# Criss-cross attention kernel: a block's three scales from one matmul and a product, and the next maximum taken ahead of the last values' low half

## The chip, the cores and the metric

The kernel runs on one core of a Trainium2 chip; the chip's other cores do nothing. The metric is the device time of one execution in microseconds. Before the change the median of three runs is 4491.33 us (4490.31 to 4500.2).

The engines of the core are named as in the profile: PE is TensorE (PEld its weight loads), DVE is VectorE, ACT is ScalarE, POOL is GpSimd, SP is SyncE, which here only issues DMAs. An engine with a q behind its name is its sequencer.

## The reference

The input x has 8 images of 512 channels and 96 x 96 pixels. For each image:

```
q = wq x + bq      (64 channels)      k = wk x + bk   (64)      v = wv x + bv   (512)
e_row[i, y, x] = q[:, y, x] . k[:, y, i]
e_col[i, y, x] = q[:, y, x] . k[:, i, x]         with -1e30 where i == y
attn = softmax over the 192 entries [e_row, e_col]
out[:, y, x] = sum_i attn_row[i, y, x] v[:, y, i] + sum_i attn_col[i, y, x] v[:, i, x]
result = gamma * out + x
```

## The kernel before

**Numbers.** The f32 operands of the large matmuls are split into a high and a low f16 half, and three products stand for one f32 product: high by high, high by low, low by high. So that the halves keep their bits, x is scaled by a power of two that belongs to its *block*: four image rows of all 512 channels (`NB` = 24 blocks an image, each 128 partitions x 4 chunks x 384 pixels, 768 KB). A block's scale comes from its largest absolute value, in these steps:

- `block_amax` (DVE, L601): reduces the block in `x_ring` to one value per partition, `x_amax`.
- `turn_amax` (PE, L801): transposes the 128 values into one row of PSUM.
- `block_powers` (DVE, L606, L608, L610): the maximum of that row; its exponent bits into `pow_row`, the reciprocal power into `inv1`.
- `spread_scale` (PE, L805 to L807): three f32 matmuls of a row of 128 constants with one value spread the three scales over the partitions: X_SCALE x inverse power (for splitting x), and the power times the factor of the values' and of the qk weights (for unscaling). The constant rows `c_u` and `c_qk` hold the weights' factors.
- `block_scale` (DVE, L615): copies the three columns from PSUM into `sc_tab`.
- `split_hi` (ACT, L453) and `split_lo` (DVE, L619): the two halves `xh` and `xl`.

**Stages.** `project(m, b, parts)` is the body for block b of image m, written once for each engine, so that the order on each engine's queue is fixed by the order of the calls. It projects q and k (`project_qk`, 12 matmuls of 384 columns, L814), three times 128 pixels of v (`project_v`, 12 matmuls of 512 columns each, L822), and the energies of the block's rows (`row_energies`, L833). v is stored to DRAM as high and low halves: `value_hi` on ACT (L480), then `value_lo` on DVE (L626), then the store by SP (L269). `row_max` on DVE (L633) and `row_exps` on ACT (L473) make the exponentials of a block's rows at the start of the next block; SP stores them (L274).

While image m is projected, image m - 1 is averaged with its weights: `step(k, g, row, j)` on PE (L856) multiplies one group of four columns or rows of v (loaded by SP into one of four `v_slot` buffers, L282) with the attention weights, for channel chunk g. An image has 4 chunks x (24 column steps + 24 row steps). Blocks take them so: for each chunk two *column blocks* with 12 steps each (blocks 0, 1, 6, 7, 12, 13, 18, 19) and four *row blocks* with 6 steps each. `quarters` deals a block's steps into four parts, 3+3+3+3 or 2+1+2+1. A step's result lies in one of three PSUM banks. Column steps are evicted in turn by ACT (L489) and DVE (L649) into `kept`; row steps are added to `kept` by DVE (L643). After that POOL adds the residual (L419), which SP loads (L291), and SP stores the output (L295). `chunk_stored` makes ACT and DVE wait, ahead of the first column eviction of a chunk, until the outputs of the chunk before are stored.

The first image is projected with no steps beside it. Between images stands `weights`: column energies, softmax factors and transposes, in which PE, ACT, DVE and POOL hand small tiles to each other. After the last image there is `weights` and then steps alone.

**Order on the queues in one block.** On DVE: `row_max(b - 1)`, `block_powers(b + 1)`, part 0; `value_lo` 0, `block_scale(b + 1)`, part 1; `value_lo` 1, part 2, `split_lo(b + 1)`; `value_lo` 2, part 3; `block_amax(b + 2)`. On PE:

```
            def project(m, b, parts):
                project_qk(m, b)
                if b + 1 < NB:
                    turn_amax(m, b + 1)
                for q, part in enumerate(parts):
                    if q > 0:
                        project_v(m, b, q - 1)
                    if q == 3:
                        row_energies(m, b)
                    if q == 1 and b + 1 < NB:
                        spread_scale(m, b + 1)
                    for s in part:
                        step(*s)
```

`project_qk(b)` waits for `xl` of the block, `turn_amax` for `x_amax`, `project_v` for the `value_lo` two before. On ACT: the load of x block b + 2 (L447), `row_exps(b - 1)`, `keep_qk(b)` (L460, L463), then `value_hi` 0, part 1, `split_hi(b + 1)`, `value_hi` 1 and 2 with their parts. On SP: the store of the exponentials of b - 1, then the steps' loads and stores part by part, each part's `store_v` behind it; it waits in this order.

## Time and profile before

| | |
|---|---|
| median of 3 runs | 4491.33 us |
| profiled execution | 4499.01 us, span 4497.2 us |
| PE busy | 3921.9 us (87%) |
| DVE busy | 2569.5 us (57%) |
| ACT busy | 1888.6 us (42%) |
| POOL busy | 1335.9 us (30%) |
| granted TensorE clock, mean | 0.857 |
| DMA | 971.36 MB, mean 216 GB/s |
| issues of one row block, KB each | `v_slot` 6 x 192, residual 6 x 192, output 6 x 192, v store 3 x 256, x 768, exponentials 144 |

The span is the profiler's, from the first to the last instruction; the profiled execution's own time is 1.8 us more. Busy shares are means over stages: the first image's projection (about 35 to 325 us), then seven times `weights` (about 130 us) and an interleaved image (about 410 us), then `weights` and 24 x 8 steps alone (about 4100 to 4497 us). Matmul records overlap, since matmuls are pipelined; the distance between two starts, not a record's length, tells what one takes of PE. The chain of waits is followed back from the last instruction and gives each stretch of time to what was being waited for.

### The profile page before, as it was taken

The page shows a single profiled execution, that of the slowest core. Times are in us where ns is not written, and L with a number is a line of the kernel's source. Part 1 is how long each engine was busy: PE and PEld are TensorE (multiplying, and loading weights), DVE is VectorE, ACT ScalarE, POOL GpSimd, SP SyncE. Part 2 cuts the span into 40 slices and gives each one's busy share as a digit, 9 for nine tenths or more (in the row PEclk, how much of TensorE's full clock was granted, in tenths as well). Part 3 has the DMA queues.
Part 4 walks back from the last instruction along what each step waited for, and adds up shares of the span by engine and source line. Part 5 has one row for each costly group of instructions (what it writes and reads, how often), then busy time and mean ns, then how long its engine had stood idle before and what let it go on. Part 6 is the DMA issues. An engine that isn't in the chain of part 4 may idle for free.

```text
span 4497.2 us, 103217 instructions
## 1 busy us (share of the span) xinstructions
PE 3921.9 (87%) x33838; PEld 2558.1 (57%) x33838; DVE 2569.5 (57%) x4190; ACT 1888.6 (42%) x4339; POOL 1335.9 (30%) x1358
## 2 busy tenths in 40 slices
PE   7997999979998799987999789987999979998766
PEld 3555555655555555565555555555555555556565
DVE  4555665655656566565665656556556555666433
ACT  3544444444443444444444444444444444443321
POOL 0004222332224322242222422225222342224424
PEclk9995999869997799968999589995999869997555
DMA  4541888628985488945999279881888728895589
GB/s 122 145 132 49 271 272 277 209 87 270 281 272 176 121 274 271 289 124 176 285 283 279 72 233 286 268 263 42 274 269 278 221 79 276 269 278 169 155 257 285
DMA packets 1064986, 971.36 MB, mean 216 GB/s; under 512 B 68048, under 2 KB 990160, under 8 KB 1064400
## 3 DMA queue, kind: packets, MB, share of 16 engines
q1 hardware_dynamic: 963024, 813.17, 59.1%
q10 hardware_dynamic: 101376, 151.01, 11.0%
q8 instruction: 291, 4.77, 0.4%
q14 instruction: 295, 2.42, 0.2%
HBM read 633.61 MB, written 330.30 MB: 214 GB/s over the span
## 4 chain that ended last, share of the span: by engine, by line
PE 44%; DMA 22%; DVE 10%; POOL 7%; issue 6%; SPq 6%; ACT 3%; POOLq 0%; DVEq 0%; ACTq 0%
PE bank L822 20%; PE bank L856 11%; DMA res<-in_x 9%; PE bank L885 7%; DMA v_slot<-v_dram 6%; DVE x_amax L601 5%; DMA row_st<-row_exp_dram 4%; POOL kept L397 3%; DMA out<-kept 3%; PE bank L881 2%; POOL res L408 2%; POOL kept L419 2%; ACT row_st L473 2%; PE bank L833 2%; SPq L295 2%
## 5 line engine op out<-in xcount | busy, mean ns | idle before, releaser
L419 POOL TENSOR_TENSOR kept<-res,kept 128x384 f32<-128x384 f32 x768 | 857.1, 1120 | 2364.9 <-DMA res<-in_x 2180.5
L626 DVE SCALAR_TENSOR_TENSOR v_st<-bank,v_st 128x512 f16<-128x512 f32 x576 | 398.0, 691 | 1079.6 <-ACT v_st L480 1074.5
L822 PE MATMUL bank<-wv_hi,xh 128*128 128x512 f16 x2304 | 886.2, 385 | 0.0
L822 PE MATMUL bank<-wv_lo,xh 128*128 128x512 f16 x2304 | 882.6, 383 | 0.0
L822 PE MATMUL bank<-wv_hi,xl 128*128 128x512 f16 x2304 | 881.2, 382 | 0.0
L480 ACT ACTIVATE v_st<-bank 128x512 f16<-128x512 f32 x576 | 345.1, 599 | 819.5 <-PE bank L822 818.9
L856 PE MATMUL bank<-roww_hi,v_slot 96*128 96x96 f16 x6144 | 531.1, 215 | 76.5 <-DMA v_slot<-v_dram 63.7
L856 PE MATMUL bank<-colw_hi,v_slot 96*128 96x96 f16 x6144 | 490.3, 216 | 112.2 <-ACT kept L489 62.4
L489 ACT ACTIVATE kept<-bank,gbv,u_col 128x384 f32<-128x384 f32 x384 | 373.7, 1004 | 420.7 <-DMA out<-kept 220.1
L643 DVE SCALAR_TENSOR_TENSOR kept<-bank,u_row,kept 128x384 f32<-128x384 f32 x768 | 452.2, 612 | 134.8 <-PE bank L856 115.1
L856 PEld LDWEIGHTS bank<-colw_hi,v_slot 96*128 96x128 f16 x6144 | 442.7, 104 | 141.6 <-ACT kept L489 69.4
L856 PEld LDWEIGHTS bank<-roww_hi,v_slot 96*128 96x128 f16 x6144 | 447.2, 102 | 132.3 <-issue 60.2
L649 DVE TENSOR_SCALAR kept<-bank,u_col,gbv 128x384 f32<-128x384 f32 x384 | 355.6, 932 | 263.2 <-DMA out<-kept 147.1
L473 ACT ACTIVATE row_st<-bank,stats 96x96 f32<-96x96 f32 x768 | 248.9, 330 | 599.6 <-DVE stats L633 599.6
L856 PE MATMUL bank<-roww_lo,v_slot 96*128 96x96 f16 x3072 | 475.4, 215 | 0.0
L856 PE MATMUL bank<-colw_lo,v_slot 96*128 96x96 f16 x3072 | 461.1, 216 | 0.0
L822 PEld LDWEIGHTS bank<-wv_hi,xl 128*128 128x128 f16 x2304 | 226.6, 98 | 280.7 <-issue 13.0
L619 DVE SCALAR_TENSOR_TENSOR xl<-x_ring,sc_tab,xh 128x1536 f16<-128x1536 f32 x192 | 379.2, 1975 | 1.6 <-ACT xh L453 1.6
L453 ACT ACTIVATE xh<-x_ring,sc_tab 128x1536 f16<-128x1536 f32 x192 | 300.1, 1563 | 118.3 <-DVE sc_tab L615 118.3
L822 PEld LDWEIGHTS bank<-wv_hi,xh 128*128 128x128 f16 x2304 | 227.5, 99 | 214.5 <-issue 11.4
L822 PEld LDWEIGHTS bank<-wv_lo,xh 128*128 128x128 f16 x2304 | 228.4, 99 | 212.8 <-issue 9.3
L601 DVE TENSOR_REDUCE x_amax<-x_ring 128x1 f32<-128x1536 f32 x192 | 333.6, 1738 | 5.0 <-DMA x_ring<-in_x 5.0
(115 smaller groups left out, 5779.6 us busy)
## 6 DMA issues: line engine op xcount, KB each, us to landing
v_slot<-v_dram SPq DMA_DIRECT2D x1536, 192.0 KB, 4.3
x_ring<-in_x ACTq DMA_DIRECT2D x192, 768.0 KB, 7.3
v_dram<-v_st SPq DMA_DIRECT2D x576, 256.0 KB, 5.1
res<-in_x SPq DMA_DIRECT2D x768, 192.0 KB, 5.0
out<-kept SPq DMA_DIRECT2D x768, 192.0 KB, 4.9
row_exp_dram<-row_st SPq DMA_DIRECT2D x192, 144.0 KB, 4.7
row_st<-row_exp_dram SPq DMA_DIRECT2D x192, 144.0 KB, 2.2
x_ring<-in_wvT SPq DMA_DIRECT2D x1, 1024.0 KB, 5.6
```

Of the source, the lines that this page charges most:

```text
L419: pool.tensor_tensor(kept[:, j * BL:(j + 1) * BL], res[:, j % RR, :], kept[:, j * BL:(j + 1) * BL], ALU.add).then_inc(s_out, 1)
L473: last = act.activation(row_st[:, b % 2, r * S:(r + 1) * S], er_ps[:, r * S:(r + 1) * S], ACT.Exp, bias=row_nmax[:, at:at + 1], accum_out= ...
L480: act.activation(v_st[:, j, :, 0, :], v_ps[(b * GR + j) % 2].rearrange("p (g c) -> p g c", g=CH), ACT.Copy, scale=1.0 / P_SCALE).then_inc( ...
L489: act.activation(kept_by_col[:, j * L:(j + 1) * L, :], b_ps[j % 3].rearrange("p (l n) -> p l n", l=L), ACT.Identity, scale=u_col[:, 0:1], ...
L601: dve.tensor_reduce(x_amax[:, b % 2:b % 2 + 1], x_ring[:, b % XR, :], AX.X, ALU.max, apply_absolute_value=True).then_inc(s_amax, 1)
L619: dve.scalar_tensor_tensor(out=xl[:, b % 2, :, :].rearrange("p c n -> p (c n)"), in0=x_ring[:, b % XR, :], scalar=sc_tab[:, b, 0:1], in1=x ...
L626: dve.scalar_tensor_tensor(out=v_st[:, j, :, 1, :], in0=v_ps[(b * GR + j) % 2].rearrange("p (g c) -> p g c", g=CH), scalar=1.0 / P_SCALE, ...
L643: dve.scalar_tensor_tensor(out=kept[:, at], in0=b_ps[j % 3], scalar=u_row[:, j:j + 1], in1=kept[:, at], op0=ALU.mult, op1=ALU.add).then_in ...
L649: dve.tensor_scalar(kept_by_col[:, j * L:(j + 1) * L, :], b_ps[j % 3].rearrange("p (l n) -> p l n", l=L), u_col[:, 0:1], gbv[:, g:g + 1], ...
L822: last = pe.matmul(v_ps[(b * GR + j) % 2], v[:, b % 2, c, j * P:(j + 1) * P], w[:, c, :], start=c == 0 and i == 0, stop=c == CH - 1 and i ...
L856: last = pe.matmul(b_ps[j % 3][:, r * S:(r + 1) * S], v[:, r, half, :], a[:, j * L + r, :], start=i == 0, stop=i == 2)
L885: last = pe.matmul(e_ps[i % 4][:, line], qk_col[i % 2][0:CQ, line], k_col[i % 2][:, line], start=False, stop=r == L - 1)
```

## The change

The spreading becomes one matmul. `block_powers` writes three neighbouring values for each block into `pow_tab`: the inverse power and twice the power. `spread_scale` multiplies a row of ones with them, and `block_scale` multiplies the three columns with `sc_unit`, which holds X_SCALE and the two weight factors on every partition and is made once in the setup, by one more matmul there. `pow_row` is now a strided view of `pow_tab`. The constant rows `c_u` and `c_qk` are gone, `c_x` moves into a corner of `res`. And `block_amax(b + 2)` moves from the end of DVE's block to the start of its fourth round (q = 3), ahead of `value_lo` 2 and part 3.

```diff
@@ -93,12 +93,14 @@
         w_amax = sb("w_amax", [P, 2], F32)
         w_scale = sb("w_scale", [P, 2], F32)
         x_amax = sb("x_amax", [P, 2], F32)
-        const_row = sb("const_row", [1, 3, P], F32)
-        c_x, c_u, c_qk = (const_row[:, i, :] for i in range(3))
+        const_row = sb("const_row", [1, 1, P], F32)
+        c_one = const_row[:, 0, :]
+        sc_unit = sb("sc_unit", [P, 3], F32)
         tiny = sb("tiny", [1, 16], F32)
-        amax1, inv1, pmax1, pinv1 = (tiny[:, i:i + 1] for i in range(4))
-        w_pow, w_inv = tiny[:, 4:6], tiny[:, 6:8]
-        pow_row = sb("pow_row", [1, NB], F32)
+        amax1, _, pmax1, pinv1 = (tiny[:, i:i + 1] for i in range(4))
+        w_pow, w_inv, unit_row = tiny[:, 4:6], tiny[:, 6:8], tiny[:, 9:12]
+        pow_tab = sb("pow_tab", [1, NB, 3], F32)
+        pow_row = pow_tab[:, :, 1]
         sc_tab = sb("sc_tab", [P, NB, 3], F32)
         u_row = sb("u_row", [P, NB], F32)
         u_col = sb("u_col", [P, 1], F32)
@@ -135,7 +137,7 @@
         g_row = res[0:1, 2, 0:S].rearrange("p (b l) -> p b l", l=L)
         row_factor, col_factor = res[0:S, 3, 0:S], res[0:S, 3, S:2 * S]
         joint, col_sumT = res[0:S, 3, 2 * S:3 * S], res[0:S, 3, 3 * S:4 * S]
-        c_v, c_one = res[0:1, 0, 0:P], res[0:1, 0, P:2 * P]
+        c_v, c_x = res[0:1, 0, 0:P], res[0:1, 0, P:2 * P]
         one = tiny[:, 8:9]
 
         bank = [ctx.enter_context(nc.psum_tensor(f"bank{i}", [P, 512], F32)) for i in range(8)]
@@ -150,7 +152,7 @@
         sc_ps = bank[4][:, SC_AT:SC_AT + 3]
         stat_ps = bank[4][0:S, 0:2 * S]
         w_ps = bank[5][0:1, 0:2 * P]
-        ws_ps = bank[6][:, 0:2]
+        ws_ps = bank[6][:, 0:5]
         factor_ps = bank[0][0:S, 0:S]
         g_ps = bank[0][0:S, S:S + 1]
         b_ps = [bank[5 + i][:, 0:BL] for i in range(3)]
@@ -368,6 +370,7 @@
             pool.memset(c_v, V_SCALE).then_inc(s_rows, 1)
             pool.memset(c_one, 1.0).then_inc(s_rows, 1)
             pool.memset(one, 1.0).then_inc(s_rows, 1)
+            pool.memset(unit_row[:, 0:1], X_SCALE).then_inc(s_rows, 1)
             pool.wait_ge(s_id0, 3)
             pool.affine_select(out=ident[:, :], in_=ident[:, :], compare_op=ALU.not_equal, fill=1.0, base=0,
                                pattern=[[-1, P]], channel_multiplier=1).then_inc(s_id, 1)
@@ -580,13 +583,14 @@
             first(dve.tensor_scalar(w_inv.bitcast(U32), w_pow.bitcast(U32), EXPONENT, EXPONENT, ALU.bitwise_xor,
                                     ALU.bitwise_and))
             first(dve.tensor_scalar(w_pow.bitcast(U32), w_pow.bitcast(U32), EXPONENT, None, ALU.bitwise_and))
-            dve.wait_ge(s_rows, 4)
-            dve.tensor_scalar(c_u, c_one, w_pow[:, 0:1], 0.25 / (X_SCALE * V_SCALE), ALU.mult,
+            dve.wait_ge(s_rows, 5)
+            dve.tensor_scalar(unit_row[:, 1:2], w_pow[:, 0:1], 0.25 / (X_SCALE * V_SCALE), None,
                               ALU.mult).then_inc(s_wpow, 1)
-            dve.tensor_scalar(c_qk, c_one, w_pow[:, 1:2], 0.25 / (X_SCALE * QK_SCALE), ALU.mult,
+            dve.tensor_scalar(unit_row[:, 2:3], w_pow[:, 1:2], 0.25 / (X_SCALE * QK_SCALE), None,
                               ALU.mult).then_inc(s_wpow, 1)
             dve.wait_ge(s_wsp, 1)
-            dve.tensor_copy(w_scale[:, :], ws_ps).then_inc(s_wset, 1)
+            first(dve.tensor_copy(sc_unit[:, :], ws_ps[:, 2:5]))
+            dve.tensor_copy(w_scale[:, :], ws_ps[:, 0:2]).then_inc(s_wset, 1)
             dve.wait_ge(s_wset, 1)
             dve.wait_ge(s_whi, 2)
             dve.scalar_tensor_tensor(out=wv_lo[:, :, :].rearrange("p c n -> p (c n)"), in0=gw,
@@ -605,14 +609,14 @@
                 dve.wait_ge(s_t1, m * NB + (b + 1))
                 dve.tensor_reduce(amax1, amax_tiny_ps, AX.X, ALU.max).then_inc(s_m1, 1)
                 dve.wait_ge(s_m1, m * NB + (b + 1))
-                dve.tensor_scalar(pow_row[:, b:b + 1].bitcast(U32), amax1.bitcast(U32), EXPONENT, None,
-                                  ALU.bitwise_and).then_inc(s_pw, 1)
-                dve.tensor_scalar(inv1.bitcast(U32), amax1.bitcast(U32), EXPONENT, EXPONENT,
+                dve.tensor_scalar(pow_tab[:, b, 1:3].bitcast(U32), amax1.bitcast(U32).to_broadcast([1, 2]), EXPONENT,
+                                  None, ALU.bitwise_and).then_inc(s_pw, 1)
+                dve.tensor_scalar(pow_tab[:, b, 0:1].bitcast(U32), amax1.bitcast(U32), EXPONENT, EXPONENT,
                                   ALU.bitwise_xor, ALU.bitwise_and).then_inc(s_pw, 1)
 
             def block_scale(m, b):
                 dve.wait_ge(s_t2, m * NB + (b + 1))
-                dve.tensor_copy(sc_tab[:, b, :], sc_ps).then_inc(s_sc, 1)
+                dve.tensor_tensor(sc_tab[:, b, :], sc_ps, sc_unit[:, :], ALU.mult).then_inc(s_sc, 1)
 
             def split_lo(m, b):
                 dve.wait_ge(s_xh, m * NB + (b + 1))
@@ -656,6 +660,8 @@
                 if b + 1 < NB:
                     block_powers(m, b + 1)
                 for q, part in enumerate(parts):
+                    if q == 3 and b + 2 < NB:
+                        block_amax(m, b + 2)
                     if q > 0:
                         value_lo(m, b, q - 1)
                     if q == 1 and b + 1 < NB:
@@ -664,8 +670,6 @@
                         step(*s)
                     if q == 2 and b + 1 < NB:
                         split_lo(m, b + 1)
-                if b + 2 < NB:
-                    block_amax(m, b + 2)
                 if b == NB - 1:
                     row_max(m, b)
 
@@ -722,12 +726,12 @@
                 dve.wait_ge(s_rsum, k * (CH * NB) + SEED)
                 dve.tensor_copy(u_row[:, :], sc_tab[:, :, 1]).then_inc(s_u, 1)
                 dve.tensor_reduce(u_col[:, 0:1], sc_tab[:, :, 1], AX.X, ALU.max).then_inc(s_u, 1)
-                dve.tensor_reduce(pmax1, pow_row[:, :], AX.X, ALU.max).then_inc(s_grow, 1)
+                dve.tensor_reduce(pmax1, pow_row, AX.X, ALU.max).then_inc(s_grow, 1)
                 dve.wait_ge(s_grow, 3 * k + 1)
                 dve.tensor_scalar(pinv1.bitcast(U32), pmax1.bitcast(U32), EXPONENT, EXPONENT,
                                   ALU.bitwise_xor, ALU.bitwise_and).then_inc(s_grow, 1)
                 dve.wait_ge(s_grow, 3 * k + 2)
-                dve.tensor_scalar(g_row, pow_row[:, :].unsqueeze(2).to_broadcast([1, NB, L]), pinv1, 0.5,
+                dve.tensor_scalar(g_row, pow_row.unsqueeze(2).to_broadcast([1, NB, L]), pinv1, 0.5,
                                   ALU.mult, ALU.mult).then_inc(s_grow, 1)
 
                 dve.wait_ge(s_fexp, 2 * k + 2)
@@ -788,13 +792,14 @@
         def _(pe):
             pe.sem_inc(s_bmm, SEED)
             pe.wait_ge(s_id, 3)
-            pe.wait_ge(s_rows, 4)
+            pe.wait_ge(s_rows, 5)
             pe.wait_ge(s_wmax, 2)
             pe.transpose(w_ps[:, 0:P], w_amax[:, 0:1], ident[:, :])
             pe.transpose(w_ps[:, P:2 * P], w_amax[:, 1:2], ident[:, :]).then_inc(s_wT, 1)
             pe.wait_ge(s_wpow, 2)
             pe.matmul(ws_ps[:, 0:1], c_v, w_inv[:, 0:1], start=True, stop=True)
-            pe.matmul(ws_ps[:, 1:2], c_x, w_inv[:, 1:2], start=True, stop=True).then_inc(s_wsp, 1)
+            pe.matmul(ws_ps[:, 1:2], c_x, w_inv[:, 1:2], start=True, stop=True)
+            pe.matmul(ws_ps[:, 2:5], c_one, unit_row, start=True, stop=True).then_inc(s_wsp, 1)
 
             def turn_amax(m, b):
                 pe.wait_ge(s_amax, m * NB + (b + 1))
@@ -802,9 +807,7 @@
 
             def spread_scale(m, b):
                 pe.wait_ge(s_pw, m * (2 * NB) + 2 * (b + 1))
-                pe.matmul(sc_ps[:, 0:1], c_x, inv1, start=True, stop=True)
-                pe.matmul(sc_ps[:, 1:2], c_u, pow_row[:, b:b + 1], start=True, stop=True)
-                pe.matmul(sc_ps[:, 2:3], c_qk, pow_row[:, b:b + 1], start=True, stop=True).then_inc(s_t2, 1)
+                pe.matmul(sc_ps, c_one, pow_tab[:, b, :], start=True, stop=True).then_inc(s_t2, 1)
 
             def project_qk(m, b):
                 pe.wait_ge(s_xl, m * NB + (b + 1))
```

## Rows read from the trace of the kernel before

**Rows 1.** The page: chain by line; the maximum (columns: busy, mean ns, idle before).

```profile
PE bank L822 20%; PE bank L856 11%; DMA res<-in_x 9%; PE bank L885 7%; DMA v_slot<-v_dram 6%; DVE x_amax L601 5%; DMA row_st<-row_exp_dram 4%; POOL kept L397 3%; DMA out<-kept 3%; PE bank L881 2%; POOL res L408 2%; POOL kept L419 2%; ACT row_st L473 2%; PE bank L833 2%; SPq L295 2%
...
L601 DVE TENSOR_REDUCE x_amax<-x_ring 128x1 f32<-128x1536 f32 x192 | 333.6, 1738 | 5.0 <-DMA x_ring<-in_x 5.0
```

**Rows 2.** Waits of PE: line, releaser, us in total, times, longest.

```profile
PE bank L856 <- DMA v_slot<-v_dram: 109.7, 161, 2.6
PE bank L801 <- DVE x_amax L601: 94.9, 177, 12.7
```

**Rows 3.** Timeline, first image: start, us, engine, line, operation, idle before and releaser.

```profile
301.37 0.33 PE L814 MATMUL bank<-xl,wqk_hi 128*128 128x384 f16 x1
...
301.87 0.27 PE L801 MATMUL bank<-ident,x_amax 128*1 128x128 f32 x1 [0.17 <-DVE x_amax L601]
...
304.35 0.38 PE L822 MATMUL bank<-wv_hi,xl 128*128 128x512 f16 x1
...
304.66 0.38 PE L805 MATMUL bank<-tiny,const_row 1*128 1x1 f32 x2
...
305.12 0.36 PE L807 MATMUL bank<-pow_row,const_row 1*128 1x1 f32 x2
...
305.41 0.39 PE L822 MATMUL bank<-wv_hi,xh 128*128 128x512 f16 x1
```

**Rows 4.** The same stretch, VectorE and ScalarE.

```profile
299.46 0.69 DVE L626 SCALAR_TENSOR_TENSOR v_st<-bank,v_st 128x512 f16<-128x512 f32 x1 [0.17 <-ACT v_st L480]
...
301.73 0.54 DVE L633 TENSOR_REDUCE stats<-bank 96x4 f32<-96x384 f32 x1
...
308.21 0.60 ACT L480 ACTIVATE v_st<-bank 128x512 f16<-128x512 f32 x1 [0.24 <-PE bank L822]
...
309.45 1.81 DVE L619 SCALAR_TENSOR_TENSOR xl<-x_ring,sc_tab,xh 128x1536 f16<-128x1536 f32 x1
```

**Rows 5.** Timeline behind a column block, second image with interleaved steps.

```profile
1002.68 0.27 PE L801 MATMUL bank<-ident,x_amax 128*1 128x128 f32 x1 [0.65 <-DVE x_amax L601]
```

**Rows 6.** Timeline of a row block and the next one's start.

```profile
1065.64 0.38 PE L822 MATMUL bank<-wv_hi,xh 128*128 128x512 f16 x1
...
1067.10 2.19 DVE L619 SCALAR_TENSOR_TENSOR xl<-x_ring,sc_tab,xh 128x1536 f16<-128x1536 f32 x1
...
1069.22 0.68 DVE L626 SCALAR_TENSOR_TENSOR v_st<-bank,v_st 128x512 f16<-128x512 f32 x1
...
1070.43 1.74 DVE L601 TENSOR_REDUCE x_amax<-x_ring 128x1 f32<-128x1536 f32 x1
...
1072.09 0.55 DVE L633 TENSOR_REDUCE stats<-bank 96x4 f32<-96x384 f32 x1
...
1072.23 0.27 PE L801 MATMUL bank<-ident,x_amax 128*1 128x128 f32 x1 [0.42 <-DVE x_amax L601]
```

**Rows 7.** Timeline of SP in that row block and behind it.

```profile
1059.45 0.35 SPq L282 DMA_DIRECT2D v_slot<-v_dram  x1
...
1074.30 0.37 SPq L274 DMA_DIRECT2D row_exp_dram<-row_st  x1
1074.97 0.35 SPq L282 DMA_DIRECT2D v_slot<-v_dram  x1
```

**Rows 8.** Line L282 on SP, 1056 to 1066 us: issue to landing.

```profile
DMA to landing us min/median/max: 4.7/5.6/5.7
```

**Rows 9.** Stretches: row stage with projection, without it; busy, clock, DMA share, GB/s.

```profile
1027.00:1096.00 69.00, 63.86 (x571) 38.60 (x569) 40.40 (x65) 26.75 (x64) 26.58 (x24) 1.00 1.03 326
4312.00:4356.00 44.00, 27.37 (x302) 22.85 (x301) 14.38 (x24) 0.00 (x0) 23.85 (x24) 0.54 1.08 318
```

**Rows 10.** Timeline at a chunk's boundary: eviction, addition, first column eviction.

```profile
1085.28 0.62 DVE L643 SCALAR_TENSOR_TENSOR kept<-bank,u_row,kept 128x384 f32<-128x384 f32 x1
...
1087.35 0.99 POOL L419 TENSOR_TENSOR kept<-res,kept 128x384 f32<-128x384 f32 x1 [1.25 <-DMA res<-in_x]
...
1094.95 1.77 ACT L489 ACTIVATE kept<-bank,gbv,u_col 128x384 f32<-128x384 f32 x2 [4.26 <-DMA out<-kept]
```

## Prediction

> **What bounds the kernel now.** I read the chain of waits on the page first. It names the projection matmul L822 most (20% of the span), but `DVE x_amax L601` holds 5%: the reduction that looks for a block's maximum, 1738 ns each, stands on the chain although VectorE is busy 57% of the time [rows 1]. Next I read the list of waits with PE as the engine: 94.9 us of PE's idle time, 177 times, ended with that reduction; 109.7 us, 161 times, ended with the landing of a `v_slot` load [rows 2]. Between these waits PE runs matmul behind matmul, so in the stages with projection PE's own work plus a short wait per block is the bound, and in `weights` and behind the last projection it is GpSimd and DMA, which the change doesn't touch.
>
> The wait has one form. PE's order in a block is the 12 qk matmuls, then `turn_amax` of the block after next; VectorE's order ends the block before with `value_lo` 2, the last evictions, and only then the maximum. So PE is through the qk matmuls before the maximum is there. In the first image it takes 0.50 us from the last qk matmul's start to the transpose's start, of which the trace calls 0.17 idle [rows 3]. Behind a column block the idle time is 0.65 [rows 5], behind a row block 0.42 [rows 6]; with the same 0.33 in front, that is 0.98 and 0.75 us. Without a wait the same turn from an f16 matmul to an f32 one is 0.31 us behind 512 columns (304.35 to 304.66) [rows 3]; behind 384 columns I estimate 0.25. The excess is 0.25, 0.73 and 0.50 us.
>
> **The change, part by part.** (1) `spread_scale` loses two of three f32 products. The three follow at 304.66, (304.90), 305.12, and the next matmul is at 305.41 [rows 3]: two of them are 305.12 - 304.66 = 0.46 us of PE, on PE's path in every block with projection. There are 24 such products per image; the one for block 0 of a later image lies among transposes that wait for GpSimd and is worth nothing.
>
> (2) The maximum is taken ahead of `value_lo` 2. It needs its x block earlier, by about 1.5 us; VectorE has waited for x once in 192 times (5.0 us, the first) [rows 1], so no wait arises. PE's excess above goes wholly if nothing else is late: the transpose could then start as soon as PE is there. What is pushed back by up to 1.74 us [rows 6] is `value_lo` 2, behind it the last part's evictions, and behind these SP's `store_v` 2 and GpSimd's addition of one row step. `row_max` is not pushed back: it stands behind the same four pieces in either order. PE does not meet the late ones at once: the bank that `value_lo` 2 frees is next written by the second projection of the next block, and a step needs the eviction three steps back.
>
> (3) `block_scale` becomes a product of 128x3 instead of a copy, 0.15 us as it is; `block_powers` writes two elements instead of one (0.14 us). The product is not in the trace; bounds from nothing to 0.1 us per block. In the first image it would be on the path (below): 0 to 2 us, I take 0.5. In other blocks PE hides it. (4) Setup: one tiny memset, one matmul and one copy more, two rows of 128 less; under 0.5 us either way, taken as 0. (5) The smaller constant row moves all later tiles by some 800 bytes per partition; nothing in the trace prices that, and I take 0 with no side preferred.
>
> *First image.* PE would need 0.25 + 0.46 = 0.71 us less per block. But VectorE and ScalarE are late next. Their loop is one serial chain: from `value_lo` 2 over the maximum to `row_max` 2.27 us; from there over the exponentials, the kept qk, `value_hi`, `value_lo`, the scale, the split to 308.21, 6.48 us less the 0.24 that it waits for PE; 1.24 to the low split's start; 1.81 for the low split [rows 4]. Sum 11.56 us. With the two waits in it, 0.24 and 0.17, it is today's block of 11.97. So a block gives 0.41 us, not 0.71; 22 blocks, 9 us, less 0.5.
>
> *Column blocks (images 1 to 7).* Block 0 saves the 0.46. The second of each pair (blocks 1, 7, 13, 19) would save 0.73 + 0.46 = 1.19. `row_max` comes about 1 us earlier there too, since VectorE no longer idles ahead of `value_lo` 2, so SP gets past the store of the exponentials sooner and its `v_slot` loads keep up; I take 1.0 each. The first of a pair at a chunk's boundary (6, 12, 18) saves nothing: it stands still until the last rows of the chunk before are stored [rows 10].
>
> *Row blocks.* PE would save 0.50 + 0.46 = 0.96. Here something else is late next, and it is nearly late today. A load issued at 1059.45 [rows 7] lands, by the median, 5.6 us later [rows 8], at 1065.05, and its step (the second of the third part) ends on PE where the projection matmul of 1065.64 starts [rows 6], so it began 0.5 us ahead of that, at 1065.1. SP issues that load only behind the store of the exponentials, which wait for `row_max`. The loop: load 5.6, the step 0.5, its eviction 0.8, low split 2.1, maximum with `value_lo` and one eviction 2.87, from `row_max` to the load's issue 1074.97 - 1072.09 = 2.88 [rows 6 to 8]; sum 14.75 against 15.52 now (1059.45 to 1074.97). That allows 0.77. The DMA engines allow less: their share is 1.03 in a row stage now; in a row stage without projection, where nothing but DMA holds the steps, it is 1.08 [rows 9]. 15.52 x 1.03 / 1.08 = 14.8, so 0.7 at most, and ahead of that limit landings get longer, which lengthens the loop one for one. Bounds 0 and 0.96; I take 0.45, in the middle, for 15 row blocks of an image (2 to 5, 8 to 11, 14 to 17, 20 to 22).
>
> The Trainium skill ("DMA: Bandwidth & Descriptors", section "Where 436 GB/s comes from") puts HBM traffic of one core at about 358 GB/s, and with the other core idle at up to 425 for large copies. A row block moves 5.26 MB by the page's issue sizes, which is 14.7 us at the first figure and 12.4 at the second; by the first the row blocks would give up to 0.8 us and the sum would be some 37 us lower, by the second DMA is no bound at all. The windows here show 326 GB/s in the row stage and 318 GB/s where DMA alone binds [rows 9], which speaks against the second.
>
> *The chunk's tail.* The last row step's eviction at a boundary is pushed back: 1085.28 now [rows 10], about 1.5 us later against its block. GpSimd adds it at 1087.35, since it waits for the residual's load; the slack is 2.07 - 0.62 - 0.2 = 1.2 us. So between 0.3 and 1.5 us reaches the store and the 4.26 us wait behind it [rows 10]; I take 0.5, three boundaries per image (the fourth has no maximum in its block).
>
> *Sum.* An image of 1 to 7: 0.46 + 4 x 1.0 + 15 x 0.45 - 3 x 0.5 = 9.7; seven, 68. First image 8.5 to 9. Together 77 us, from the profiled execution's 4499.0 to 4422. That execution is 7.7 us above the median of the runs shown (4491.3), so the median should come to 4414.
>
> **Rivals.** *A: PE is the bound throughout.* Landings don't lengthen and PE's saving is kept: 0.46 + 4 x 1.19 + 15 x 0.96 = 19.6 per image, 137 for seven, less the tails (up to 11), plus 9: 135, so 4356. For it: row blocks of exactly PE's length are the rule. Against: the load that lands 0.05 us ahead of its step [rows 6 to 8]. *B: the row stage is bound by DMA or by SP's loop already.* Row blocks give 0 to 0.15 and the tails cost 0.8: 0.46 + 4.0 + 1.5 - 2.4 = 3.6 per image, 25 for seven, 34 with the first: 4457. For it: share 1.03, the 161 waits for `v_slot` [rows 2]. *C: slower.* One mechanism: the pushed-back eviction of a block's last row step holds GpSimd's addition, the addition holds SP (which waits for it in order ahead of the next store and residual load), and SP holds the `v_slot` loads behind. It decides once that addition is later than SP's turn at it. The eviction lies between 1069.9 and 1070.43 [rows 6]; 1.5 us later, and 1.2 us for the hand-over and the addition, is 1073.1, and SP is not past the store of the exponentials before 1074.30 [rows 7], so 1.2 us are left. Then a row block costs 0.5 us more instead of less (1.5 pushed back, 0.96 gained on PE but not usable), and the tail 1.5: 0.46 + 4.0 - 7.5 - 4.5 = -7.5 per image, 53 for seven, less 9: 4535. *D: no change beyond noise.* Row blocks 0, tails 1.5, columns held by their loads at half: 4491. The change does what it says, I see no way in which it would not.
>
> **How the numbers follow.** My case 0.58 (4390 to 4440), A 0.15, B 0.14, D 0.05, C 0.08. Faster by over 0.2% (9 us, about what a measurement of this kernel can tell) is my case, A and B: 0.87; within it 0.05; slower 0.08. The predicted time is my case's. The range reaches from near A, with part of its row blocks' gain (4358), to B (4462); with that it leaves C, D and the extremes of A and B out.
>
> **What would show it.** PE's waits for `x_amax` should go from 94.9 us to nearly nothing, and the distance from last qk matmul to transpose to 0.25; the spreading to one pair of records, 0.23 to 0.3 us; a block of the first image to 11.5 or 11.6 us, with PE now waiting for the low split's `xl`; a row block to about 15.0, with PE's wait for `v_slot` up from 109.7 us (towards 150 to 200) in the second step of a block's third part; VectorE's idle time ahead of `value_lo` 2 gone. PE's wait behind the boundary's store should be as long as before or somewhat longer. I am wrong if row blocks stay at 15.4 or more, or if they fall to 14.5, or if SP is seen waiting for GpSimd's addition.

## The result, and the profile after

After the change the median is 4466.55 us (4458.35 to 4490.41, eight runs), beside 4495.93 us before (4486.21 to 4500.2, eight runs). The ratio is 0.9944, 95% interval [0.9925, 0.9963]: faster by 0.56%, or some 25 to 29 us where 77 were forecast. The profiled execution took 4467.22 us, its span is 31.8 us shorter. The time lies 4.6 us above the range.

The page after, span, engines, clock and the `v_slot` loads; then its chain by line, which answers to the first row of [rows 1]:

```profile
span 4465.4 us, 101687 instructions
...
PE 3864.7 (87%) x33072; PEld 2512.5 (56%) x33072; DVE 2578.9 (58%) x4191; ACT 1892.9 (42%) x4339; POOL 1346.3 (30%) x1359
...
PEclk9995999769996799958999599985999869997555
...
v_slot<-v_dram SPq DMA_DIRECT2D x1536, 192.0 KB, 4.6
```

```profile
DMA res<-in_x 11%; PE bank L825 10%; DMA v_slot<-v_dram 10%; PE bank L859 8%; PE bank L888 7%; DMA row_st<-row_exp_dram 4%; DVE xl L623 3%; POOL kept L400 3%; POOL kept L422 3%; DMA out<-kept 3%; SPq L297 2%; ACT row_st L476 2%; PE bank L817 2%; PE bank L884 2%; POOL res L411 2%
```

The maximum is gone from the chain; the projection matmul (L822 before, L825 now) fell from 20% to 10%, the `v_slot` load rose from 6% to 10%. PE's waits (line, releaser, us in total, times, longest) answer to [rows 2]:

```profile
PE bank L859 <- DMA v_slot<-v_dram: 194.4, 246, 2.2
...
PE bank L859 <- ACT kept L492: 72.8, 24, 4.2
...
PE bank L859 <- DVE kept L647: 20.4, 27, 1.5
...
PE bank L806 <- DVE x_amax L605: 13.5, 1, 13.5
```

The waits for the maximum went as forecast, from 94.9 us to one of 13.5 us at the start: 81.4 us less. The waits for `v_slot` rose from 109.7 us to 194.4, 161 times to 246: 84.7 us more. So the wait changed its name and kept its length; over the span PE's idle time even rose, from 575 to 601 us. What the kernel gained is work of PE, 57 us less of it (3921.9 to 3864.7). All of the rise lies in the interleaved images (47.5 to 139.3 us); behind the last projection the loads cost as before (62.1 and 55.1 us).

To see where, I put the distances between the first qk matmuls of neighbouring blocks side by side, as means over images 1 to 7 in us (from the starts in each profiled trace):

| kernel | first image, a block | block 0 | 1, 7, 13, 19 | 6, 12, 18 | 2, 8, 14, 20 | 3, 9, 15, 21 | 4, 10, 16, 22 | 5, 11, 17 |
|---|---|---|---|---|---|---|---|---|
| before | 11.97 | 19.68 | 19.98 | 22.99 | 15.54 | 15.56 | 15.64 | 16.04 |
| after | 11.34 | 19.06 | 20.76 | 22.66 | 15.32 | 14.89 | 15.15 | 16.32 |
| scales only | 11.53 | 19.31 | 20.16 | 22.57 | 15.36 | 15.34 | 15.48 | 15.98 |
| maximum only | 11.64 | 19.60 | 21.48 | 22.98 | 15.03 | 15.07 | 15.96 | 15.65 |
| before, ring of 6 | 11.97 | 19.57 | 18.58 | 24.73 | 15.52 | 15.40 | 15.41 | 15.41 |
| after, ring of 6 | 11.34 | 19.32 | 17.52 | 26.45 | 14.27 | 14.27 | 14.40 | 15.29 |
| after, idle matmuls | 11.34 | 18.90 | 20.11 | 22.31 | 15.30 | 14.72 | 15.31 | 15.65 |

The first image gave 13.7 us (277.0 to 263.3 from its first block to its last). The seven interleaved images gave 22.0 (2825.7 to 2803.7). The stages outside them took some 4 us more, which leaves the 31.8. The second column blocks, which were to give 1.0 us each, take 0.78 more.

The stretches of such blocks show what they have in common (columns: stretch, its length, busy time of PE, PEld, DVE, ACT, POOL with counts, granted clock, DMA share, GB/s). Before, three of 28:

```profile
1108.40:1128.10 19.70, 18.17 (x212) 12.22 (x210) 11.64 (x17) 11.32 (x21) 0.00 (x0) 1.00 0.69 208
1650.60:1670.90 20.30, 18.26 (x211) 12.20 (x209) 11.61 (x17) 11.30 (x21) 0.00 (x0) 1.00 0.69 203
2834.80:2856.30 21.50, 19.73 (x212) 13.28 (x210) 11.65 (x17) 11.30 (x21) 0.00 (x0) 0.92 0.63 192
```

After, three of 28:

```profile
1515.80:1535.90 20.10, 17.79 (x208) 11.91 (x206) 11.46 (x17) 11.54 (x21) 0.00 (x0) 1.00 0.67 205
1081.80:1103.10 21.30, 19.25 (x209) 12.99 (x207) 11.43 (x17) 11.55 (x21) 0.00 (x0) 0.92 0.64 193
3126.80:3149.70 22.90, 20.52 (x207) 13.24 (x205) 11.48 (x17) 11.49 (x21) 0.00 (x0) 0.85 0.60 180
```

Such a block comes in kinds. At the full clock it took 19.74 us on average before (25 of 28) and 19.56 after (13 of 28). Where the granted clock stood at its lower level (1.2 GHz) for a part of it, a *half-rate stretch*, so that the block's mean is 0.92 or 0.85, it took 21.96 before (3 of 28) and 21.8 after (15 of 28). The change made the slow kind frequent, and even the fast kind gained only 0.18 us. Over the seven images together, the share of the clock not granted is worth 59.6 us before and 109.2 us after (stretches at half rate, half their length counted). The granted clock of the span went from 0.857 to 0.841. In the second column blocks PE's waits come to 45.4 us before (18.2 for the maximum, 27.2 for loads, one load wait in each block at least) and 54.3 after, all for loads; the clock not granted to 5.1 and 34.1 us. Per block that is 0.3 us more of waiting and 1.0 more for the clock, less 0.46 for the two products: 0.9, beside the 0.78 measured.

The blocks 5, 11 and 17 tell the same. Before, none of 21 had a half-rate stretch. After, 15 of 21 have none and take 15.45 us, which is 0.59 less than before; six have one and take 18.52. Each of these six waits 1.9 to 2.2 us for the load of the second step of its third part, the step that the prediction had named.

The waits in the first of the three stretches after the change stand close together, PE's timeline with the idle time in brackets:

```profile
1519.47 0.20 PE L859 MATMUL bank<-colw_hi,v_slot 96*128 96x96 f16 x1 [0.43 <-DMA v_slot<-v_dram]
...
1523.92 0.20 PE L859 MATMUL bank<-colw_hi,v_slot 96*128 96x96 f16 x1 [0.88 <-DMA v_slot<-v_dram]
...
1525.60 0.22 PE L859 MATMUL bank<-colw_hi,v_slot 96*128 96x96 f16 x1 [1.01 <-DMA v_slot<-v_dram]
```

Steps 14, 15 and 16 wait for their loads, 2.32 us together; before, the same block of the same image held one wait for the maximum (0.65 us) and one for a load (1.50 us).

SP's own waits show what became of the loads. SP's wait for the exponentials fell from 281.5 to 114.8 us, and the load of column step 16 is issued 1.8 us behind the start of step 12 instead of 2.6. But it lands after 5.4 us instead of 4.0 (medians over images 1 to 7), so that it arrives 7.2 us behind that start and not 6.5.

The first image, timeline after, answers to [rows 3, 4]:

```profile
263.74 1.75 DVE L605 TENSOR_REDUCE x_amax<-x_ring 128x1 f32<-128x1536 f32 x1
...
265.68 0.33 PE L817 MATMUL bank<-xl,wqk_hi 128*128 128x384 f16 x1
...
265.84 0.27 PE L806 MATMUL bank<-ident,x_amax 128*1 128x128 f32 x1
...
266.00 0.55 DVE L637 TENSOR_REDUCE stats<-bank 96x4 f32<-96x384 f32 x1
...
268.63 0.38 PE L810 MATMUL bank<-pow_tab,const_row 1*128 1x3 f32 x2
...
268.94 0.39 PE L825 MATMUL bank<-wv_hi,xh 128*128 128x512 f16 x1
...
272.15 0.58 ACT L483 ACTIVATE v_st<-bank 128x512 f16<-128x512 f32 x1
...
272.76 0.69 DVE L630 SCALAR_TENSOR_TENSOR v_st<-bank,v_st 128x512 f16<-128x512 f32 x1 [2.13 <-ACT v_st L483]
...
273.37 1.81 DVE L623 SCALAR_TENSOR_TENSOR xl<-x_ring,sc_tab,xh 128x1536 f16<-128x1536 f32 x1
...
275.10 1.75 DVE L605 TENSOR_REDUCE x_amax<-x_ring 128x1 f32<-128x1536 f32 x1
...
275.24 0.34 PE L817 MATMUL bank<-xh,wqk_hi 128*128 128x384 f16 x1
```

The transpose now follows the last qk matmul by 0.16 us (0.50 before). One pair of records, 268.63 to 268.94, stands for the spreading. The low split ends at 275.18 and the next block's first qk matmul starts at 275.24: PE waits for `xl`, as the loop of VectorE and ScalarE said. The sum of the loop is 2.26 (263.74 to 266.00) + 6.15 (to 272.15) + 1.22 + 1.73 = 11.36 us.

### The profile page after: what moved, and what is told of

The parts are those of the page before. It is cut to its first block, busy times and chain, and to the rows that moved or that the text cites. A ratio compares the mean times of both kernels' runs of the same rounds, so it can differ in the third digit from the quotient of the medians.

```text
span 4465.4 us, 101687 instructions
## 1 busy us (share of the span) xinstructions
PE 3864.7 (87%) x33072; PEld 2512.5 (56%) x33072; DVE 2578.9 (58%) x4191; ACT 1892.9 (42%) x4339; POOL 1346.3 (30%) x1359
## 4 chain that ended last, share of the span: by engine, by line
PE 31%; DMA 28%; DVE 11%; SPq 8%; issue 8%; POOL 8%; ACT 5%; POOLq 0%; DVEq 0%; ACTq 0%
DMA res<-in_x 11%; PE bank L825 10%; DMA v_slot<-v_dram 10%; PE bank L859 8%; PE bank L888 7%; DMA row_st<-row_exp_dram 4%; DVE xl L623 3%; POOL kept L400 3%; POOL kept L422 3%; DMA out<-kept 3%; SPq L297 2%; ACT row_st L476 2%; PE bank L817 2%; PE bank L884 2%; POOL res L411 2%
## 5 line engine op out<-in xcount | busy, mean ns | idle before, releaser
L422 POOL TENSOR_TENSOR kept<-res,kept 128x384 f32<-128x384 f32 x768 | 867.9, 1135 | 2337.3 <-DMA res<-in_x 2150.8
L825 PE MATMUL bank<-wv_hi,xh 128*128 128x512 f16 x2304 | 897.9, 390 | 0.0
L825 PE MATMUL bank<-wv_lo,xh 128*128 128x512 f16 x2304 | 893.8, 388 | 0.0
L825 PE MATMUL bank<-wv_hi,xl 128*128 128x512 f16 x2304 | 891.4, 387 | 0.0
L859 PE MATMUL bank<-roww_hi,v_slot 96*128 96x96 f16 x6144 | 541.1, 215 | 144.8 <-DMA v_slot<-v_dram 123.6
L859 PE MATMUL bank<-colw_hi,v_slot 96*128 96x96 f16 x6144 | 509.9, 219 | 148.0 <-ACT kept L492 72.8
L859 PEld LDWEIGHTS bank<-colw_hi,v_slot 96*128 96x128 f16 x6144 | 458.6, 106 | 183.0 <-ACT kept L492 79.1
L647 DVE SCALAR_TENSOR_TENSOR kept<-bank,u_row,kept 128x384 f32<-128x384 f32 x768 | 454.9, 609 | 159.2 <-PE bank L859 153.4
L653 DVE TENSOR_SCALAR kept<-bank,u_col,gbv 128x384 f32<-128x384 f32 x384 | 344.8, 927 | 270.4 <-DMA out<-kept 138.3
L859 PE MATMUL bank<-colw_lo,v_slot 96*128 96x96 f16 x3072 | 478.6, 219 | 0.0
L825 PEld LDWEIGHTS bank<-wv_hi,xl 128*128 128x128 f16 x2304 | 229.1, 99 | 287.9 <-issue 25.9
L825 PEld LDWEIGHTS bank<-wv_hi,xh 128*128 128x128 f16 x2304 | 230.3, 100 | 222.3 <-issue 22.4
L825 PEld LDWEIGHTS bank<-wv_lo,xh 128*128 128x128 f16 x2304 | 230.9, 100 | 218.8 <-issue 19.9
```

Of the source, the lines that this page charges most:

```text
L422: pool.tensor_tensor(kept[:, j * BL:(j + 1) * BL], res[:, j % RR, :], kept[:, j * BL:(j + 1) * BL], ALU.add).then_inc(s_out, 1)
L647: dve.scalar_tensor_tensor(out=kept[:, at], in0=b_ps[j % 3], scalar=u_row[:, j:j + 1], in1=kept[:, at], op0=ALU.mult, op1=ALU.add).then_in ...
L653: dve.tensor_scalar(kept_by_col[:, j * L:(j + 1) * L, :], b_ps[j % 3].rearrange("p (l n) -> p l n", l=L), u_col[:, 0:1], gbv[:, g:g + 1], ...
L825: last = pe.matmul(v_ps[(b * GR + j) % 2], v[:, b % 2, c, j * P:(j + 1) * P], w[:, c, :], start=c == 0 and i == 0, stop=c == CH - 1 and i ...
L859: last = pe.matmul(b_ps[j % 3][:, r * S:(r + 1) * S], v[:, r, half, :], a[:, j * L + r, :], start=i == 0, stop=i == 2)
```

## The experiments

Two theories. **Ring:** the steps are held by the four `v_slot` buffers. A buffer comes round no faster than step, issue and landing of its load; the removed wait of PE was time in which the loads landed. **Late evictions:** what the maximum pushes back, `value_lo` 2 and the last evictions, holds PE, SP or GpSimd. A third stood by, that DMA throughput binds, and a fourth, that the shifted tile addresses slow the DMAs. Each *expected* text below was written ahead of its run; times are medians, and each ratio is to the kernel before, run beside it.

### Each half alone

The scales only: the kernel after, with the maximum put back behind `value_lo` 2.

```diff
-                    if q == 3 and b + 2 < NB:
-                        block_amax(m, b + 2)
...
+                if b + 2 < NB:
+                    block_amax(m, b + 2)
```

> Only the first half of the change: one matmul and a product for the three scales; the maximum stays at the block's end. Theory (ring): the steps are held by the ring of four v_slot buffers, each of which comes round no faster than step + issue + landing (0.5 + 0.8 + 3.5 to 5.4 us), so PE's 0.46 us per block show in the first image (about -9 us) and hardly in the interleaved ones (0 to -15): 4471 to 4488 beside 4496. PE's waits for x_amax stay at 90 us or rise. Rival (late evictions): what ate the gain is the eviction and value_lo 2 pushed back by the maximum; then this half alone gives its 0.46 us in some 160 blocks and the first image, -70 to -85: about 4415. Rival (addresses): the shifted tiles slow the DMAs; then this kernel, which has them shifted too, gives no more than the first image's gain or less, and its v_slot landings are longer than before's 4.3 us median.

Measured: 4473.71 us, ratio 0.9946 [0.9923, 0.9969]. The time lies in the ring theory's range, and PE's waits for the maximum stay at 95.8 us, as it had them.

The maximum only: the kernel before, with the move of `block_amax` alone, three matmuls for the scales.

> Only the second half: the maximum ahead of value_lo 2; three matmuls for the scales and the tile addresses as before. Ring: first image -5 us (0.25 x 22), interleaved images little, -5 to -20 together, PE's wait for v_slot up from 110 us by 50 or more, x_amax waits gone: 4470 to 4488. Late evictions: no gain or a loss, 4495 or more. Addresses: the maximum's full gain, 0.50 to 0.73 us in some 130 blocks, -70 us: about 4425, and a granted clock as before.

Measured: 4496.56 us, ratio 1.0001 [0.9985, 1.0016]: worth nothing. That is above what the ring theory gave it, and is what late evictions expected. But PE's list says `v_slot`:

```profile
PE bank L856 <- DMA v_slot<-v_dram: 154.7, 200, 2.2
```

and in its table row the blocks 1, 7, 13, 19 lost 1.50 us; in 20 of the 28 the clock fell. Three of the four kinds of row block gained 0.4 to 0.5 us, but the blocks 4, 10, 16, 22 lost 0.3. The first half gained its 0.45 us a block in the first image (11.97 to 11.53) and 0.2 in row blocks, not the 0.46 that late evictions needed. The addresses are cleared: the kernel with the old ones (maximum only) has `v_slot` landings of 4.6 us like after, the one with the new ones (scales only) 4.3 like before. Between the first two theories these two runs did not decide.

### Six buffers instead of four

The same edit in the kernel after and in the kernel before; the second hunk makes room for the buffers.

```diff
-VR = 4
+VR = 6
...
-        roww_lo = sb("roww_lo", [S, S, S], F16)
+        roww_lo = colw_lo
```

> After the change, with six v_slot buffers instead of four. To make room the low halves of the row weights lie in the bytes of the column weights' low halves, so the averages over rows use wrong low halves; no instruction is left out. Ring: PE's waits for v_slot fall from 194 us to under 30, the granted clock goes back from 0.841 to 0.86 or more, and the kernel is 60 to 130 us below the next one (the kernel before with the same ring). DMA as the bound: the row stage's share stays at 1.05 to 1.1, row blocks stay near 15.2, and the distance to the next kernel is under 35 us. Late evictions: PE's waits for the evictions L647 and L653 grow and the distance is under 40 us.

Measured: 4356.83 us, ratio 0.9672 [0.9648, 0.9696].

> Before the change, with six v_slot buffers, the row weights' low halves in the column weights' bytes as in the kernel above. Ring: the waits for v_slot (110 us) and the half-rate stretches that they bring go, 60 to 110 us off: 4385 to 4435; the waits for x_amax stay at 95 us. DMA as the bound: 4470 or more.

Measured: 4447.88 us, ratio 0.9878 [0.9854, 0.9903]. So with six buffers the change is worth 91 us and not 29. PE's waits in after with the ring of six, then in before with it:

```profile
PE bank L859 <- ACT kept L492: 156.7, 24, 7.8
...
PE bank L859 <- DMA v_slot<-v_dram: 50.6, 83, 1.7
```

```profile
PE bank L856 <- ACT kept L489: 100.4, 26, 6.9
PE bank L801 <- DVE x_amax L601: 96.2, 177, 13.0
PE bank L856 <- DMA v_slot<-v_dram: 51.2, 80, 1.9
```

and a row stage of after with it, in the windows' columns:

```profile
984.80:1041.90 57.10, 57.10 (x529) 34.87 (x527) 38.43 (x64) 24.64 (x57) 22.91 (x21) 1.00 1.06 335
```

PE is busy in the whole of it, and a row block takes 14.27 us. That is what PE needs (15.4 to 15.5 less 0.96, or a little less), and under the 14.8 that I had worked out as the limit of DMA. The limit comes later, at the chunk's boundary: blocks 6, 12, 18 take 1.7 us more than in the kernel without the change, PE's wait behind the stored outputs grew from 100.4 to 156.7 us. This half-agrees with DMA as the bound: a part is given back, later. Whether the stores' transfers or GpSimd's additions ahead of them cause it is not shown; SP's wait for the additions grew too, from 143.3 to 200.6 us. Three expectations missed. PE's waits for `v_slot` in after with six buffers are 50.6 us and not under 30; but 43.8 of them stand behind the last projection, and in the interleaved images only 6.8 us are left of 139.3. Before with six buffers came out 13 us above its range. And the granted clock of after did not recover (0.842): the second column blocks have no half-rate stretch any more, but all 21 boundary blocks have one, and the clock not granted there rose from 51.2 to 93.9 us. A new wait came up as well, 22.0 us for the low split's `xl`, most of it at the boundary. Late evictions are refuted as the cause: every eviction is as late in this kernel, and PE's wait for L647 is 21.8 us, as in after (20.4, of which 2.9 in the interleaved images).

The halves with six buffers:

> The first half alone (one matmul and a product) with six v_slot buffers, the row weights' low halves in the column weights' bytes as in the two ring kernels. With the loads covered, PE's 0.46 us show in nearly every block: first image -9, some 20 blocks of each of seven images -64, less a third that the boundary takes back: 45 to 65 us below the ring kernel without the change (4448), 4383 to 4403. If the two halves' gains are not their own but depend on one another, under 25.

Measured: 4397.99 us, ratio 0.9777 [0.9750, 0.9804].

> The second half alone (the maximum ahead of value_lo 2) with six buffers. It was worth nothing with four (0.9999 to 1.0016 of before). Ring: now it removes PE's waits of 0.25 us in the first image and 0.5 to 0.73 us in 19 blocks of each later image, -75 at most, less what the boundary takes back: 35 to 60 us below 4448, 4388 to 4413. Late evictions: still nothing, 4440 or more.

Measured: 4378.09 us, ratio 0.9735 [0.9710, 0.9760]. Set against the ring kernel without the change, the scales give 50 us and the maximum 70, both together 91 (by the ratios 45, 64 and 93); that the boundary keeps the rest is likely, since its blocks take 25.52 and 25.83 us with one half and 26.45 with both. The half that was worth nothing with four buffers is the better one with six. It did better than expected by 10 us.

### Where in the ring's round

First SP's store of the exponentials goes from ahead of part 0's loads to behind them.

```diff
+                    if q == 0 and b > 0:
+                        store_row_exp(m, b - 1)
```

> After the change, with SP's store of the exponentials of the block before moved behind the first part's steps, so that the v_slot loads of these steps are not held by row_exps. If the ring's issue part is what binds (SP held by the exponentials), steps 4, 10, 16, 22 of a row stage no longer wait, row blocks go from 15.2 to 14.5, and the time from 4467 to about 4400 to 4430. If it is the landing under DMA load that binds, the loads come earlier and land as late: within 10 us of after. Late evictions: no change.

Measured: 4470.90 us, ratio 0.9935 [0.9915, 0.9956], the same as after. Column step 16's load is issued 0.8 us after step 12's start instead of 1.8, and lands after 6.1 us instead of 5.4 (medians over images 1 to 7). In the row stages too the steps 4, 10, 16 and 22 still wait for their loads; of the row blocks the first kind became 0.4 us shorter and the third 0.4 us longer. My loop through `row_max`, the exponentials and SP was a real chain of events, but shortening it makes the load take longer and arrive hardly earlier.

Then the maximum goes behind `value_lo` 2 but stays ahead of the last evictions, so that the v store is not pushed back.

```diff
                     if q > 0:
                         value_lo(m, b, q - 1)
+                    if q == 3 and b + 2 < NB:
+                        block_amax(m, b + 2)
```

> After the change, with the maximum behind value_lo 2 but ahead of the last part's evictions: SP's store of v and the PSUM bank come as early as before, the evictions are late by the maximum still. Ring: nothing of this was the limit, within 10 us of after (4457 to 4477). Late value_lo: its delay put the v store into the v_slot loads' way; then 20 us or more below after. Late evictions: as after, and PE's waits for L647 stay at 20 us.

Measured: 4475.94 us, ratio 0.9950 [0.9928, 0.9972], as after; the v store's place is no cause. PE's wait for L647 is 15.7 us, a little under the 20 expected. In the first image the block went back to 11.53 us: there the maximum no longer fills the time in which VectorE waits for `value_hi` 2.

Then ScalarE's load of x goes from the block's start to its second part.

```diff
                     if q > 0:
                         value_hi(m, b, q - 1)
+                    if q == 1 and b + XR < NB:
+                        load_x(m, b + XR)
```

> After the change, with the load of x two blocks ahead (768 KB) issued by ScalarE ahead of the second part and not at the block's start. If that load's traffic is what lengthens the landings of steps 15 to 18 in the second column block (7.2, 5.4, 5.3, 5.3 us in after), these fall to 3 us, that block from 20.8 to under 20 us, and its half-rate stretches (in 15 of 28 blocks) become rare: 4430 to 4455. If not, the time stays within 10 us or rises, where the maximum comes to wait for x. In row blocks it may move the long landing from step 3 of six to another one, no sum expected.

Measured: 4491.08 us, ratio 0.9995 [0.9965, 1.0026]. The load of x is what lengthens the landings: steps 15 to 18 of the second column block now land in 2.9 to 3.0 us, and that block takes 20.20 us, half-rate stretches in 10 of 28. But the long landings went to steps 19 to 21 (5.5 to 5.7 us instead of 2.5 to 2.8), block 0 went from 19.06 to 21.93 us, and the maximum came to wait for x. So the move cures one place and harms others, and its time says nothing on the first alone:

```profile
PE bank L859 <- DMA v_slot<-v_dram: 257.5, 320, 2.7
...
DVE x_amax L605 <- DMA x_ring<-in_x: 78.2, 70, 5.2
```

Last, how the steps are cut into four parts: six row steps as 1, 2, 1, 2 instead of 2, 1, 2, 1.

```diff
-    cuts = [(q * n + 3) // 4 for q in range(5)]
+    cuts = [(q * n + 1) // 4 for q in range(5)]
```

> After the change, with a row block's six steps dealt 1+2+1+2 and not 2+1+2+1; column blocks are as they were. Ring: the step whose load is issued behind the exponentials' store then stands behind the third projection, 2.6 us later, and no longer waits; row blocks 14.5 to 14.8 instead of 15.3, boundaries longer by part of it: 4410 to 4445. DMA as the bound: row blocks stay at 15.0 or more and the time within 10 us of after. Late evictions: two evictions instead of one stand behind the maximum, so the boundary's wait grows by 0.6 us and the time rises.

Measured: 4454.12 us, ratio 0.9906 [0.9875, 0.9937]. The row blocks 2, 8, 14, 20 take 14.29 us and 3, 9, 15, 21 take 14.73, but 4, 10, 16, 22 take 15.87. PE's waits for loads in the first of these kinds are gone (22.4 us in after, 0.3 here); in the third they rose from 20.8 to 28.5 us. The time lies 12 us below after, and 9 us above its expected range; the intervals overlap, so this gain is likely and not shown.

### The clock's part

Ahead of column steps 14, 15 and 16 of every second column block, PE gets matmuls without use, 28 in all.

```diff
+                if not row and not isinstance(k, int):
+                    for _ in range({14: 6, 15: 10, 16: 12}.get(j, 0)):
+                        pe.matmul(b_ps[j % 3][:, 0:192], wv_hi[:, 0, 0:P], wv_lo[:, 0, 0:192], start=True,
+                                  stop=True)
                 pe.wait_ge(s_vin[j % VR], k * (16 * PER_IMAGE // VR) + 16 * (used + 1))
```

> After the change, with idle matmuls on PE where it waited for v_slot in the second column block of a pair: 6, 10 and 12 of 192 columns ahead of column steps 14, 15 and 16 (0.08 us each at full clock), written to the bank that the step then overwrites; nothing of the computation is left out. Theory (half rate is a cost of its own): PE has work in place of the waits, the 15 of 28 second column blocks with half-rate stretches go to 3 or fewer, that block from 20.8 to 19.6 us, 25 to 40 us in all: 4427 to 4442 beside after's 4467. If the half-rate stretches are only a sign of the waits and cost nothing beside them, the time stays within 8 us of after; if the fillers are on the path, it rises by up to 28 x 2.2 = 62 us and steps that did not wait before become late. Late evictions: no change.

Measured: 4435.13 us, ratio 0.9869 [0.9846, 0.9892]: 784 matmuls without use (28 in each of 28 blocks) make the kernel some 31 us faster than after. None of the 28 second column blocks has a half-rate stretch, and they take 20.11 us instead of 20.76; that is 18 us of it. The clock not granted in the seven images fell from 109.2 to 60.8 us, the level of before. PE's wait for `v_slot` shrank by 56 us, since part of it is now work:

```profile
PE bank L863 <- DMA v_slot<-v_dram: 138.1, 173, 2.6
```

The block did not reach 19.6: beside the 19.56 us of a full-clock block in after, the matmuls without use cost 0.55. Over 28 blocks that is 15 us, against 34.1 us of clock given back, and the difference is the 18 us measured. Of the rest, the blocks 5, 11 and 17 give most (15.65 us instead of 16.32, half-rate stretches in 2 of 21 instead of 6); a boundary block takes 22.31 instead of 22.66. Why the blocks around became faster is not shown. The Trainium skill ("Perfetto Trace Analysis", section "Matmul Optimizations") says that the matmul engine scales power with utilization, so that matmuls should run back to back in batches. This run agrees (0 of 28 blocks instead of 15), and its fillers compute nothing. The Trainium skill ("TensorE: Matmul & The Clock Gate", section "A second HAM failure mode: psum-queue depth-cycling") tells of a kernel in which frequent short idle times between groups of matmuls made the clock swing. There the cause was another, the cycling through PSUM banks; 15 of 28 such blocks after, with waits of at most 1.8 us each, and none of 28 with the idle time filled, agree with it.

> The same idle matmuls together with the row blocks' deal of 1+2+1+2. That deal alone gave a ratio of 0.9906 to before; if the two gains stand side by side this is the fastest kernel that computes everything: 0.982 to 0.986, 4415 to 4430. If the fillers do nothing, 4450.

Measured: 4417.22 us, ratio 0.9815 [0.9790, 0.9839], within the expected times, and the fastest kernel here that leaves nothing out: 1.85% below before, where the change alone gives 0.56%.

## Why the prediction was wrong

- *The direction and the steps on PE* were right. The turn lost its excess, to 0.16 us where I took 0.25. The spreading lost its two products. Nothing waits for x.
- *First image:* the bound was named rightly, the loop of VectorE and ScalarE with PE waiting for `xl`. It gave 13.7 us and not 9. The loop measures 11.36 us where I summed 11.56: the low split to the maximum is 1.73 and not 1.81, ScalarE's part 6.15 and not 6.24. The product (0.15 us, as the copy) cost nothing.
- *Column blocks: this step failed.* It said of the `v_slot` loads that they "keep up; I take 1.0 each". They do not. Measured is +0.78 us for each of 28 blocks, 50 us off the sum of 77, nearly the whole miss. SP does get past the exponentials sooner, as the step said, but a load issued sooner lands later. I had followed the loads in a row block and found one 0.05 us ahead of its step, and had not followed them in a column block. There the trace of the kernel before had a wait for a load in every one of the 28 blocks already (27.2 us): the wait for the maximum was time in which loads landed, and without it PE waits for them instead. About 0.8 us of the 1.8 missing per block are such waits. The other 1.0 is the clock, which stood at its lower level in 15 of 28 blocks instead of 3 and has no term in my sum at all. With the wait for loads taken away (ring of six) the same blocks go from 18.58 to 17.52 us, 1.06 us, as the term had it.
- *Row blocks:* the mean of the three kinds that I can set side by side, -0.22, -0.67 and -0.49, is -0.46 for a forecast of -0.45. The blocks 5, 11 and 17 came out at +0.28: 15 of 21 gained 0.59 us, and six lost 2.5 us by a long wait and the clock, which again has no term. The signs named for the row stage came true: 14.9 to 15.3 us for most row blocks, and 194.4 us of waits for `v_slot`, in the step foretold. The limit by DMA share, 14.8 us, was wrong as a limit of a block (14.27 measured with six buffers), probably since outputs and residuals can lag until the boundary (where a block takes 26.45 us with six buffers).
- *The tail:* forecast 0.5 us longer, measured 0.33 shorter for a boundary block. The misses of the row blocks and of the tail cancel, by luck (15 us against 17).
- *The rivals:* B's time (4457) was closest, but its mechanism, row blocks that give nothing, was not what happened. C did not happen: SP waits for GpSimd's addition 116.8 us before and 117.0 after. D's time was summed wrongly, its own terms give 4497. No rival had the clock in it.

Open: which waits let the clock fall. A second column block with waits of 0.43, 0.88 and 1.01 us kept the full clock, and one with 0.47 and 0.95 did not; a row block with one wait of 2.22 us kept it, and others with 2.14 or 2.16 did not. So neither the number of waits nor their length decides alone.

## What to carry to other kernels

A wait that PE is spared may have been the cover of another: before a wait is counted as gained, list for each kind of block how far ahead of its use every load lands, and take no more than the smallest of these. Where loads go round in a ring, its depth can be worth more than the edit (here 110 us after the change and 48 before, against 29), and issuing a load earlier beside a large one made its landing longer. When waits remain on TensorE, price the clock too: in the 28 second column blocks 9 us more of waits, at other places, came with 29 us more of clock not granted, and matmuls without use in their place paid.

## What was not expected of the hardware

- A block whose granted clock averaged 0.92 or 0.85 took about 2.2 us more than one at 1.00, at nearly the same work. This came in 15 of 28 blocks with waits of at most 1.8 us each, and in none of 28 with 28 matmuls of 192 columns ahead of the waiting steps.
- A load issued 1.0 us earlier took 0.7 us longer to land (6.1 us instead of 5.4), beside a load of 768 KB; the same loads landed in 2.9 to 3.0 us where the large one was issued later.
